# A three-layer graph network: TensorE's program over the tiles without loops and branches

## The diff under test

TensorE's loops over the tiles (`pe.Fori`) become Python loops, so that every tile's instructions stand in the program once for each tile. The branches around slots 16 and 17 go, with the load of `need` on TensorE: all 18 slots are multiplied, and what a skipped gather left in the buffer is multiplied with zeros. GpSimd keeps its loops and branches; only the first tile in bf16 parts now gathers all of its slots. The load of `slot0_i`, a tile's first slot, stays.

```diff
@@ gpsimd, one_window
-                        need = pool.value_load(need_i[0:1, MACRO:MACRO + 1], min_val=0, max_val=99)
-                        window(0, MACRO, 1, need, in_parts=True, afresh=True)
+
+                        window(0, MACRO, 1, None, in_parts=True)
@@ tensor, slots
-                    if need is not None and k >= SURE:
-                        with pe.If(need >= k):
-                            add_slot(to, phase, k, None, in_parts, False, False)
-                        continue
                     ins = add_slot(to, phase, k, first if k == 0 else None, in_parts, k == 0, k == ORDER[-1])
@@ tensor, steady
-                    need = pe.value_load(need_i[0:1, bass.ds(t, 1)], min_val=0, max_val=99)
...
-                    slots(phase, n, ORDER[at_product:], None, need, beside, ps, in_parts)
+                    slots(phase, n, ORDER[at_product:], None, beside, ps, in_parts)
@@ tensor, one_window
-                with pe.Fori(4, MACRO - 2) as t:
+                for t in range(4, MACRO - 2):
                     steady(0, t, PLACES[0])
...
-                with pe.Fori(0, DENSE_1 // 2 - 1) as i:
+                for i in range(0, DENSE_1 // 2 - 1):
                     for u in range(2):
                         macro(2 * i + u + 1, 1 - u)
...
-                with pe.Fori(0, SIXES - 1) as i:
+                for i in range(0, SIXES - 1):
                     six(i)
...
-                with pe.Fori(0, DENSE // 2) as i:
+                for i in range(0, DENSE // 2):
                     for into in range(2):
                         steady(2, 2 * i + into + 1, LAST_PLACES[2], with_dense(i, into),
                                ps=ps_sums[(WINDOWS[2] + into + 1) % 2], in_parts=True)
```

More of the change, by code:

```diff
@@ L1498, in add_slot, with slots @@
                           start=start, stop=stop)
-            def slots(phase, n, ks, first, need=None, beside=None, ps=None, in_parts=False):
+            def slots(phase, n, ks, first, beside=None, ps=None, in_parts=False):
                 to = ps_acc if ps is None else ps
@@ L1611, in steady @@
                     at_turn, at_hidden, at_product = places
-                    slots(phase, n, ORDER[0:at_turn], first, None, beside, ps, in_parts)
+                    slots(phase, n, ORDER[0:at_turn], first, beside, ps, in_parts)
                     if phase < 2:
                         turn(phase, s)
-                    slots(phase, n, ORDER[at_turn:at_hidden], None, need, beside, ps, in_parts)
+                    slots(phase, n, ORDER[at_turn:at_hidden], None, beside, ps, in_parts)
                     if phase == 0:
                         hidden(s)
-                    slots(phase, n, ORDER[at_hidden:at_product], None, need, beside, ps, in_parts)
+                    slots(phase, n, ORDER[at_hidden:at_product], None, beside, ps, in_parts)
                     if phase < 2:
                         product(phase, s, t - 1 if phase == 1 else None)
-                    slots(phase, n, ORDER[at_product:], None, need, beside, ps, in_parts)
+                    slots(phase, n, ORDER[at_product:], None, beside, ps, in_parts)
                 def building(i, start=1):
```

## The program it belongs to

```python
loops = jnp.arange(n); src = concat([src, loops]); dst = concat([dst, loops])
deg = segment_sum(ones, dst);  dinv = where(deg > 0, rsqrt(deg), 0)
norm_edge = dinv[src] * dinv[dst]
h = x                                   # (6250, 256)
for W, b in ((W1, b1), (W2, b2), (W3, b3)):   # 256->512, 512->512, 512->256
    msg = (h @ W)[src] * norm_edge[:, None]
    h = relu(segment_sum(msg, dst) + b)
out = layernorm(x + h)
```

## Baseline

| what | value |
|---|---|
| time, median of 3 runs | 2515.91 us |
| profiled execution: time, span | 2515.89 us, 2514.1 us |
| TensorE matmuls busy | 2263.9 us (90%), 13162 instructions |
| TensorE weight loads busy | 1549.6 us (62%) |
| VectorE busy | 1034.6 us (41%) |
| ScalarE busy | 523.2 us (21%) |
| GpSimd busy | 1783.9 us (71%) |
| q0, the gathers' DMA queue | 406.11 MB, 54.9% of 16 engines |
| chain that ended last | PE 54%, POOL 16%, issue 13%, DMA 9%, DVE 4%, POOLq 4% |

### Its profile

How to read it: one execution, slowest core, us unless ns; L and a number is a source line. 1 busy time by engine, 2 the same in 40 slices (tenths; PEclk the granted TensorE clock), 3 DMA queues, 4 the chain that set the end, 5 groups by cost and what they waited for, 6 DMA issues and landing times.

```text
span 2514.1 us, 41823 instructions
## 1 busy us (share of the span) xinstructions
PE 2263.9 (90%) x13162; PEld 1549.6 (62%) x13163; DVE 1034.6 (41%) x1315; ACT 523.2 (21%) x1322; POOL 1783.9 (71%) x1870
## 2 busy tenths in 40 slices
PE   6977888889989897999999999999999799999998
PEld 6855566667766663444444444444444588888887
DVE  8877333223322312444444444444444233333332
ACT  6611222222222211222222222222222000000000
POOL 4177777777777775777777777777777676767674
PEclk9788999999999999999999999999999899999999
DMA  6346667666776665888888888888888788878784
GB/s 213 119 120 196 210 196 206 200 193 204 206 207 199 192 202 166 255 260 264 265 265 275 264 264 264 262 265 266 259 273 266 257 261 249 253 246 253 247 246 141
DMA packets 233957, 575.10 MB, mean 229 GB/s; under 512 B 40428, under 2 KB 96611, under 8 KB 233875
## 3 DMA queue, kind: packets, MB, share of 16 engines
q0 software_dynamic: 128864, 406.11, 54.9%
q1 hardware_dynamic: 88659, 127.07, 14.4%
q10 hardware_dynamic: 16352, 40.77, 4.8%
HBM read 483.44 MB, written 90.36 MB: 228 GB/s over the span
## 4 chain that ended last, share of the span: by engine, by line
PE 54%; POOL 16%; issue 13%; DMA 9%; DVE 4%; POOLq 4%; ACTq 0%; ACT 0%; DVEq 0%; SPq 0%
POOL rows L671 16%; PE ps_acc L1493 8%; PE ps_h L1582 8%; PE ps_T L1582 8%; DMA rows<-table,idx 7%; PE ps_acc L1497 6%; PE ps_d L1497 6%; PE ps_o L1549 5%; PE ps_d L1594 3%; PE ps_d L1493 3%; PE ps_h L1537 3%; POOLq L680 2%; DMA rows<-table_parts,idx 2%; PE ps_d L1451 2%; POOLq L732 1%
## 5 line engine op out<-in xcount | busy, mean ns | idle before, releaser
L671 POOL DMA_INDIRECT rows<-table_parts,idx x917 | 868.3, 947 | 321.8 <-issue 271.8
L671 POOL DMA_INDIRECT rows<-table,idx x912 | 870.0, 954 | 299.5 <-issue 282.9
L892 DVE SCALAR_TENSOR_TENSOR sel<-ps_e,firsts,dstT 128x1152 f32<-128x1152 f32 (+1 forms) x226 | 320.3, 1418 | 710.5 <-PE ps_acc L1493 275.9
L1497 PE MATMUL ps_acc<-rows,sel 128*128 128x512 f32 (+2 forms) x1122 | 492.9, 570 | 81.8 <-DMA rows<-table,idx 50.8
L1493 PE MATMUL ps_acc<-rows,sel 128*128 128x256 bf16 (+1 forms) x2301 | 380.8, 283 | 82.4 <-DMA rows<-table_parts,idx 47.2
L1497 PE MATMUL ps_d<-rows,sel 128*128 128x512 f32 (+1 forms) x850 | 413.1, 612 | 46.1 <-DMA rows<-table,idx 46.1
L1497 PEld LDWEIGHTS ps_acc<-rows,sel 128*128 128x128 f32 x1122 | 209.7, 203 | 241.4 <-issue 148.0
L1493 PEld LDWEIGHTS ps_acc<-rows,sel 128*128 128x128 bf16 x2301 | 228.9, 101 | 139.4 <-DMA rows<-table_parts,idx 57.2
L1549 PE MATMUL ps_o<-w,hT 128*128 128x512 f32 (+1 forms) x784 | 269.2, 486 | 1.2 <-ACT hT L1264 1.2
L1497 PEld LDWEIGHTS ps_d<-rows,sel 128*128 128x128 f32 x850 | 151.4, 195 | 192.0 <-issue 110.9
L972 DVE TENSOR_TENSOR acc<-ps_acc,acc 128x256 f32<-128x256 f32 (+1 forms) x78 | 39.5, 506 | 461.7 <-PE ps_acc L1493 351.4
(11 more groups left out here) (190 smaller groups left out, 1914.7 us busy)
## 6 DMA issues: line engine op xcount, KB each, us to landing
built<-made_tiles SPq DMA_DIRECT2D x72, 384.0 KB
made_tiles<-built ACTq DMA_DIRECT2D x72, 384.0 KB
rows<-table_parts,idx POOLq DMA_INDIRECT x917
rows<-table,idx POOLq DMA_INDIRECT x912
table<-made SPq DMA_DIRECT2D x49, 256.0 KB, 3.2
acc<-table SPq DMA_DIRECT2D x49, 256.0 KB
built<-made_tiles SPq DMA_DIRECT2D x24, 416.0 KB
made_tiles<-built ACTq DMA_DIRECT2D x24, 416.0 KB
```

Source lines behind the costliest of these rows:

```text
L671: pool.indirect_dma_start(out=to, out_offset=None, in_=its[0:nodes, :], in_offset=bass.IndirectOffsetOnAxis(ap=idx[:, of, k:k + 1], axis=0 ...
L892: v.scalar_tensor_tensor(to[:, k:k + FRONT, :], numbers.unsqueeze(1).broadcast_to([P, FRONT, P]), firsts[:, bass.ds(t, 1)], dstT[:, bass.d ...
L1497: return mm(to[:, 0:w], sel[:, k, :], rows_of[phase][:, k, 0:w] if first is None else first, start=start, stop=stop)
```

## Forecast, written ahead of the run

Gathers of GpSimd were taken to bound the first two layers and TensorE the last. The terms 7.5 + 6 + 2 + 1 - 1 = 15.5 us led to 2531 us, with a range of 2515 to 2550.

## Timing with the edit

The edit cost 0.81% of the run time.

The changed kernel takes 2535.74 us (median of 9 runs, 2531.44 to 2543.98) against 2516.44 us before (10 runs). The ratio is 1.0081, with a 95% interval of 1.0068 to 1.0093: 19.3 us slower, 0.8%.

The account below looks back on a forecast made before the run.

Parts of the forecast that it names:

- the term for layer 2: Layer 2, gathers set the pace: TensorE's idle 1.6 us per tile absorbs most of some 42 us added; 6 us come through.
- The last layer, forecast at 7.5 us: Last layer, TensorE sets the pace: 23 added slots of 0.33 us on 24 tiles, all on the path, 7.5 us.
- Layer 1, forecast at 2 us: Layer 1: 10 us and a little for float32 tiles added, against 16.6 us of slack in nine tiles; 2 us.
- one tile with more gathers, at 1 us: GpSimd: one tile gathers one or two slots more, 1 us.
- The removed jumps, credited with 1 us: Layer 1: three jumps back removed, each 5.23 us of TensorE, but gathers run on regardless; credit of 1 us.
- the rival that wanted 15 us from them: Layer 1's jumps are on the path, 15 us; layer two absorbs its addition; near 2510 us. Faster by over 0.2%: 0.08.

## Looking back

### Why the prediction was right, and where a term was too small

The prediction was 2531 us with a range of 2515 to 2550, slower with a chance of 0.75; measured are 2535.74 us, 19.3 us more than before, where the sum gave 15.5. The way and the range were right; the term for layer 2 was less than half of what a run of its own shows.

**The main cause** is the work of the 112 slots that TensorE now multiplies and that the branches had skipped, in the two layers where it can hold up the end. With the loops written out and the branches kept the kernel took 2517.06 us against 2517.01 (ratio 0.9995, 0.9983 to 1.0007). With the loops and branches out and the skipped slots left out by a fixed list it took 2518.36 us (1.0004, 0.9995 to 1.0014). With the loops kept and all slots multiplied it took 2539.16 us (1.0084, 1.0060 to 1.0109).

**The last layer, forecast at 7.5 us: right.** The step was that TensorE is busy for 179.9 of 180 us there, so each added slot of 0.33 us lengthens the kernel. With all slots multiplied in this layer alone the kernel was 10.1 us slower (6.8 to 13.3). In the traces the layer takes 517.7 to 520.3 us without the slots (five kernels, mean 519.0) and 526.4 to 528.0 us with them (three kernels, mean 527.2): 8.2 us, which is 25 slots at 0.33 us.

**Layer 2, forecast at 6 us: that the gathers set the pace and that only a part comes through was right, the size was not.** The step was that the gathers set the pace, that TensorE has 1.6 us of idle time per tile to absorb 0.88 us in, and that only tiles with few gathers let something through. With all slots multiplied in layer 2 alone the kernel was 14.6 us slower (10.6 to 18.9), about a third of the 41 us of added work, or 0.30 us per slot.

What failed was reading the idle time as slack. It lies ahead of the last slots of a tile, where TensorE waits for gathers; what is added behind it puts off the beginning of the next tile all the same, and GpSimd may refill slots 12 to 17 of the one buffer only once TensorE has begun that tile. In all 48 tiles, before and after, GpSimd stands at that point and waits for TensorE, and its gathers run on meanwhile only because it has 3.4 to 4.1 us of them in hand (medians of the four traces without added slots in layer 2). With all slots multiplied it has 2.4 to 2.5 us, and the gathers stop more often, in part at slot 12, waiting for TensorE, and in part before slot 1 of the next tile, where GpSimd's own queue, let go late, is still busy with the increments that stand for skipped gathers (1.37 and 1.10 us at the place looked at) and the load of `need`. Time lost so isn't won back, since GpSimd's engine has next to no idle time elsewhere in the layer. The stops sum to 0.4 to 3.1 us without slots added in the layer and to 9.6, 14.4 and 18.1 us with all of them; the layer lasts 1021.5 us on average without and 1029.9, 1032.6 and 1037.9 us with, longer by about as much.

It was my theory afterwards that the price is paid where TensorE needs 19.2 us for a tile (18.35 before) and a tile's 15 gathers only 18.8 us, and that the tiles beside which no dense tile of layer 3 is built, which hold the longest waits, absorb their share. It fell: slots added in those 16 tiles alone, 17 of 48, cost 4.8 us (2.5 to 6.8), a third of the layer's price, and 16 of the 17 stops at slot 12 stand right behind such a tile. That a larger reserve would remove the price is not shown: no run enlarged the buffer or took the increments out.

**Layer 1, forecast at 2 us, and one tile with more gathers, at 1 us: the first can't be told from zero, the second is zero.** Layer 2 starts at 963.8 and 964.2 us in the traces with all slots in layer 1 and at 962.8 to 964.7 us in those without. Added are 0.33 us per tile there, and the gathers go on at 144 or 145 in 180 us. The one tile gathers nothing more, as it needed all of its slots before: the gathers are 917 and 912 in both traces.

**The removed jumps, credited with 1 us: nothing that can be measured, and the rival that wanted 15 us from them fell.** Before, two jumps back in layer 1, and not three, left TensorE idle for 5.23 and 4.87 us. With the jumps gone TensorE waits at the place of the first for 0.81 us for VectorE and for 1.12 + 3.10 us for gathers, with the branches kept. In the changed kernel's timeline of TensorE this reads:

```profile
545.25 1.84 PE L1493 MATMUL ps_acc<-rows,sel 128*128 x15 [0.81 <-DVE acc L972]
...
551.46 2.08 PE L1493 MATMUL ps_acc<-rows,sel 128*128 128x256 bf16 x9 [3.82 <-DMA rows<-table_parts,idx]
```

So at the place of the first stall TensorE now has a wait for gathers that the stall had covered. The Trainium skill, page "Runtime: NRT & Kernel Launch", section "Instruction fetch mechanics", says that a taken branch to a target outside the prefetched pages forces a fetch first, and gives this as a reason why kernels prefer full unrolling. The stall of 5.23 us in the long loop of layer 1 agrees with the first half; the measured ratio of 0.9995 shows that here unrolling bought nothing. The same section says that a long program is streamed and that crossing a block is mostly hidden; 1.75 MB of instructions for 0.93 at an unchanged time agree.

That the total came within 3.8 us is in part luck, as errors of opposite sign met: layer 2 was too low, by 8.6 us against the run of its own, and the 3 us for layer 1 and for one tile with more gathers were too high. The layers' own prices sum to 24.7 us, 5.4 us more than the whole change; with 3 to 4 us of uncertainty on each, it stays open whether the layers act on each other.

### What to carry to other kernels

A branch that skips work is worth the work it skips on the engine that sets the pace, and its own cost should be measured with the work held fixed: here loops, branches and loads of TensorE were free, and the skipped slots were worth 19.3 us. Idle time inside a tile absorbs added work only if the work stands ahead of the wait; behind it, it puts off the release of the buffer, and a producer without idle time can't win back a stop. When two engines are within a few per cent of each other, look in the trace for where the producer waits for the consumer and how much work it has in hand there, and not at the mean idle time of the consumer.

### What was unexpected of the hardware

The gathers keep the same distance, 1.25 us from start to start for 128 rows, with rows of 1.5 KB (bf16 parts) and of 2 KB (float32), at a DMA share of 0.68 and of 0.83: 145 in 180 us in layers 1 and 2 alike. A skipped gather isn't free on GpSimd: the increment in its place keeps the instruction queue busy for 0.91 us (median of 223 in the kernel with all slots in layer 2 alone), nearly as long as a gather keeps the engine, 0.95 us.
